# New orders of work for the four engines of a transformer block with two attentions

## What was changed

Only the four strings of ORDER are other. Every generator yields the same steps as before, the letters of each string occur as often, and buffers and semaphore waits are the same; how the steps of different generators interleave on an engine is new.

```diff
 ORDER = {
     "pe": (
-        "aaaaasaasaatstttbtstvtbttvtbbtstbbtvtstbtbtvtstaaataaatvtstaatavtabbtbbtatatvtabbtaatavabbabsbaabbsb"
-        "btbbtvbtaabtsvbbaasatatvtbbatavabbaaabbaabbaabbabbabbaabbsbababsbtsbtbvtstaatvtaatvatbabvaabbabaabab"
+        "aaaaasaasatsattbtbtvtsbbtttvtstbbtbtbvtstaaataaatvstaatatatvtsatattvtbbabbtaatatvtabbtatsvaabbtbsbtv"
+        "bbabtbabtbvbaabasabbaatstaavaabbtaatavabbaabbaabbsbabbbabbtbtbsbbvbaabstbbtsvtaatvtabbtavabbababaaab"
         "bbbbb"),
     "act": (
-        "aaaaaaeaeeeeekeeeeaebkeeecbekecbbbbeekeecbebeekeceeekeceeaeekcaaakcaaaaacaaabbaeabbebbbebbebbbebbeae"
-        "eaaabbaabaabaaababaabbbbaebabbebeeebbeeeaaaabbbb"),
+        "aaaaaaeeeeaeeekeeaebebkecbbeeekebcbebeeekbceeeekceeaeakeceeaekecaaaaaakacaaeceaabbebbebbbbbbbbaabeeb"
+        "aaeeaaaaaaabbaaabbaeebbabbbbbebbbebebeeeaaababbb"),
     "dve": (
-        "aaaammmmarmmmramrmkmrkmkmrmkmrkmrkmbrkbkmmkmbrmkrmkmmkmbrkrmkmmkmrrkmkmakmrmrkakkaaakkaaakaaaaaabaaa"
-        "ammbrbbmbmkrbbbbkrbbbbcrkbbbbbkmmcramrkmrkrcakkcaaababaaabbabaaabaaaabababaaabmbbbbbmbbrbbmmrkbbrmbr"
-        "kmrckrmkmkrckrakckacabaaaabbbbbb"),
+        "aaaammmmarmmrmmrmakrmkmkmrbkrmmbkmkmrrkmkmmbkmrrbkmkmmkmrrmkmakmrkmakrmmkmkrmakraakaaaakaaaakakaaakm"
+        "marbrkmkbmrcbbbkrbbbkbbbcbbbabbbbmmarrkamkmaarcarkakaacaaabaaaaabaaaaabbbmmbrrbkbbkbmbbbbbcbbbrmbbbb"
+        "krmmrkmrckmrkarckkacabaaabbabbbb"),
     "pool": (
-        "lllnlnnnnnnnnnnnnnnnaaaannbnbnbbnnnnaaaabbnbnbnnnnnn"),
+        "lllnnlnnnnnnnnnnnnnnaaaannnnbbbbnnnnaaaannbbnbbnnnnn"),
 }
```

## What the kernel has to compute

```python
mod = (silu(c) @ wmod).reshape(16, 6, 1, 128)          # sa, ca, ga, sb, cb, gb
h = layernorm(x) * (1 + ca) + sa                       # x: 16 samples, 256 tokens, 128 wide
x = x + ga * causal_attention(h, Wq, Wk, Wv, Wo)       # 16 heads, keys 8 wide, values 64 wide
h = layernorm(x) * (1 + cb) + sb
y = h
for l in range(2):
    t = shift_token(y)                                 # half of the channels from the token before
    q, k, v = split(t @ wqkv[l])                       # 8 heads of 64
    q, k = rotary(l2norm(q) * q_scale[l], l2norm(k) * k_scale[l])
    y = y + local_attention(q, k, v) @ wo[l]           # window of 64 tokens, and the one before
    t = layernorm(shift_token(y)) * ln_g[l] + ln_b[l]
    a, g = split(t @ w1[l] + b1[l])
    y = y + (a * gelu(g)) @ w2[l] + b2[l]
x = x + gb * y
```

## The kernel as it stood

| | |
|---|---|
| measured, median of 3 runs | 195.62 us (195.02 to 196.78) |
| profiled execution | 195.6 us |
| its span, slowest core | 193.8 us (all cores 191.2 to 193.8) |
| PE busy | 163.4 us (84%) |
| DVE busy | 134.6 us (69%) |
| ACT busy | 130.0 us (67%) |
| POOL busy | 80.6 us (42%) |
| chain that ended last | PE 51%, DVE 24%, ACT 12%, issue 7%, DMA 3%, POOL 1% |

### Profiler output for the unedited kernel

The page is one execution under the profiler, slowest core; times in us unless marked ns, Lnnn a source line. Parts: engine busy times, 40 slices in busy tenths (PEclk is TensorE's granted clock), DMA queues, the critical chain, the costliest instruction groups (busy, mean ns, idle before and its releaser), DMA issues.

```text
span 193.8 us, 3864 instructions; the slowest of 8 cores (191.2 to 193.8 us)
## 1 busy us (share of the span) xinstructions
PE 163.4 (84%) x1266; PEld 109.4 (56%) x1266; DVE 134.6 (69%) x494; ACT 130.0 (67%) x404; POOL 80.6 (42%) x98
## 2 busy tenths in 40 slices
PE   6699769799999899979695969996799487898863
PEld 4474346555675655754374848653256376677652
DVE  0237773787658556997999774742989999886552
ACT  2335986879796467569941885399686688632863
POOL 0060954616554403672598250000737879440000
PEclk9856957999999999999999999999799969999999
DMA  5998500000000000200020000000020200000000
GB/s 144 265 322 288 194 0 0 0 3 0 0 5 0 0 2 3 54 2 2 3 54 0 3 0 3 0 0 2 2 54 0 56 2 3 2 0 3 0 27 27
DMA packets 2963, 7.39 MB, mean 38 GB/s; under 512 B 512, under 2 KB 1280, under 8 KB 2816
## 3 DMA queue, kind: packets, MB, share of 16 engines
q1 hardware_dynamic: 2656, 6.63, 11.4%
q10 hardware_dynamic: 288, 0.53, 1.2%
HBM read 5.84 MB, written 0.26 MB: 32 GB/s over the span
## 4 chain that ended last, share of the span: by engine, by line
PE 51%; DVE 24%; ACT 12%; issue 7%; DMA 3%; POOL 1%; DVEq 0%; ACTq 0%; POOLq 0%
PE ps_t L435 7%; PE ps_v L455 5%; PE ps_d L555 5%; PE ps_d L538 5%; DVE prob_local L806 4%; PE ps_d L600 4%; DVE probT L826 4%; PE ps_s L404 4%; PE ps_d L521 4%; DMA wmod<-in_wmod 3%; PE ps_v L475 3%; DVE rot L266 2%; PE ps_d L581 2%; DVE rsq L919 2%; ACT prob_causal L633 2%
## 5 line engine op out<-in xcount | busy, mean ns | idle before, releaser
L359 POOL TENSOR_TENSOR rot<-raw,table 128x512 f32<-128x512 f32 x16 | 21.6, 1352 | 40.4 <-DVE raw L929 40.4
L342 POOL TENSOR_TENSOR prob_causal<-prob_causal,inv_causal 128x256 f32<-128x256 f32 (+1 forms) x32 | 25.7, 826 | 24.4 <-DVE inv_causal L833 24.4
L633 ACT ACTIVATE prob_causal<-prob_causal,nmx_causal 128x128 f32<-128x128 f32 x64 | 28.4, 447 | 8.6 <-DVE nmx_causal L791 8.3
L826 DVE COPY probT<-ps_t 128x384 f32<-128x384 f32 (+1 forms) x40 | 24.3, 607 | 11.8 <-PE ps_t L435 11.5
L641 ACT ACTIVATE prob_local<-prob_local,nmx_local 128x128 f32<-128x128 f32 x64 | 24.9, 394 | 8.0 <-DVE nmx_local L806 7.9
L555 PE MATMUL ps_d<-w_qkv,hs 128*128 128x512 f32 x48 | 25.5, 645 | 1.3 <-DVE hs L857 0.6
L348 POOL TENSOR_TENSOR prob_local<-prob_local,inv_local 128x512 f32<-128x512 f32 x16 | 16.7, 1050 | 16.4 <-DVE inv_local L837 16.4
L435 PE MATMUL ps_t<-tables,prob_causal 128*128 128x128 f32 x96 | 18.2, 302 | 2.7 <-DVE probT L826 2.6
L581 PE MATMUL ps_d<-tables,rot 128*128 128x128 f32 x64 | 15.9, 288 | 5.3 <-POOL rot L266 3.3
L435 PEld LDWEIGHTS ps_t<-tables,prob_causal 128*128 128x128 f32 x96 | 11.2, 149 | 13.8 <-issue 11.8
L806 DVE CUSTOM_DVE_ANT_0 prob_local<-ps_s,masks,rn 128x128 f32<-128x128 f32 x64 | 18.3, 345 | 0.3 <-PE ps_s L420 0.2
(11 more groups left out here) (113 smaller groups left out, 364.8 us busy)
## 6 DMA issues: line engine op xcount, KB each, us to landing
w_qkv<-in_wqkv SPq DMA_DIRECT2D x1, 1536.0 KB, 13.9
vl<-vl SPq DMA_DIRECT2D x8, 128.0 KB, 2.3
w<-in_w SPq DMA_DIRECT2D x1, 768.0 KB, 15.9
w_v<-in_wv SPq DMA_DIRECT2D x1, 512.0 KB, 7.9
w_oa<-in_wo_a SPq DMA_DIRECT2D x1, 512.0 KB, 9.4
w_ol<-in_wo_l SPq DMA_DIRECT2D x1, 512.0 KB, 14.8
wmod<-in_wmod ACTq DMA_DIRECT2D x1, 384.0 KB, 6.7
w<-in_w SPq DMA_DIRECT2D x1, 384.0 KB, 15.5
```

The costliest lines, as they stand in the source:

```text
L342: last = nc.gpsimd.tensor_tensor(p, p, inv[0][:, two, t:t + 1].broadcast_to(p.shape), ALU.mult)
L359: nc.gpsimd.tensor_tensor(rot1[s][:, n, :].rearrange("p (a h d) -> p a h d", a=2, d=DH), raw[s][:, n, :].rearrange("p (a h d) -> p a h d", ...
L633: A(p[:, cols], p[:, cols], ACT.Exp, scale=-1.0, bias=nmx[0][:, slot, t:t + 1], accum_out=sums[0][:, slot, t:t + 1]).then_inc(exped, 1)
L826: V_.tensor_copy(probT[m][:, i % NPT[m], :], ps_t[:, 0:n]).then_inc(kept, 1)
```

## Timing with the edit

The kernel now needs 2.7% less time.

| | before | after |
|---|---|---|
| median | 195.44 us (4 runs) | 190.42 us (189.95 to 190.61, 4 runs) |
| ratio | | 0.9728, 95% interval 0.9677 to 0.9779 |
| profiled execution | 195.6 us | 190.49 us |
| span, slowest core | 193.8 us | 188.7 us (all cores 184.9 to 188.7) |

The account below looks back on a forecast made before the run. The prediction took the path to pass from engine to engine, with fixed orders deciding who waits. Its terms, -2.6 - 1.5 + 0.8 + 0.2 = -3.1 us, took 195.6 to 192.5 us, range 188.6 to 196.4.

Parts of the forecast that it names:

- Two table loads go: ACT, a's layer-1 norm leaves the gap between b's Gelu and its preload: two loads of 1.28 us go, 2.6 us gained.
- The stretch between the layers fills: DVE, 130 to 140 us: a's layer-1 attention starts ahead of b's MLP work and fills idle time, 1.5 us gained.
- The preload behind b's last square: ACT, last MLPs: a's preload now stands behind b's square, ahead of b's Ln; 0.8 us lost on the final chain.
- b's extra steps: DVE, after the first layer-1 maximum: sample b has 24 steps in place of 19, 0.2 us lost.
- The clock: PE, 150 to 160 us, granted clock 0.83: waiting at a lower clock was part of the slower case, with 2 us of waits.
- The way to the slower side: b's five postponed DVE steps fall where DVE is full: 3.5 us plus 2 us of waits, 198 us; slower by over 1% 0.16.

## Review

### Why the prediction was right, and which of its terms were not

The forecast was 3.1 us off 195.6, to 192.5 us, in a range from 188.6 to 196.4, faster by over 1% with a chance of 0.62. Measured are 5.0 us, to 190.42 (0.9728 of the kernel before): the direction and the range held, and the gain is 1.6 times the forecast. That the sum came this near is in part luck: the two gains in it, 2.6 and 1.5 us, were too large by 1.7 us together, one term had the wrong sign, and most of what the end gained, 3.0 us, was not in it.

**The main cause.** The gain belongs to the four orders as one schedule: the new one runs sample a further ahead of sample b (30.3 us instead of 20.1 at the residual behind the causal attention, on core 0 of both kernels), so that b's MLP falls between a's projections and a's attention of the next layer, and no long wait of PE is left. Of PE's waits of 3.0, 2.5 and 2.0 us behind 90 us none longer than 1.1 us remains, on the same core. On that core 2.5 of the 4.3 us are idle time of PE that is gone, and 1.8 us are busy time that the same 1266 matmuls no longer take. Two falls of the clock are gone there, and one of them, at 104 us, cost 1.6 us by itself. That it is one schedule is shown by splices of the old orders and the new: the new first half with the old second half is 0.4% slower than the kernel before, the old first half with the new second half is 0.4% slower as well, and the old orders with two loads removed and the new end are 2.7% slower. Each splice also has a seam for which no order was tuned, so they show that the parts don't stand alone, and not what each is worth. That the lead of sample a is what makes the schedule work is read from the traces; no run changed the lead alone.

**Two table loads go, put at 2.6 us: the mechanism was right, the size too large.** In the old order a norm of sample a stood between b's Gelu and the preload behind it, and cost two extra loads of 1.28 us. Without them, and nothing else changed, the kernel took 0.9919 of the time before, that is 1.6 us less. That the loads lay on the chain did not make their full length the price: behind them PE's next wait, for DVE's copy hs, grew from 0.6 to 1.2 us on core 0. The Trainium skill, "ScalarE: Activation LUTs", section "Table sets: the hidden batching unit", counts one load for Ln followed by Exp, since one set holds both. In the old order the trace differs, with a load of 1.28 us before each of the two, and the measurement decides; with the preload put ahead of them it agrees, as both then ran without a further load. The Trainium skill, "ScalarE: Activation LUTs", section "What ACT_TABLE_LOAD costs", has 1283 ns for the load itself, and the trace agrees with 1.28 us.

**The stretch between the layers fills, put at 1.5 us: it fills, but the worth is not shown.** From 130 to 140 us DVE's work rose to 8.82 us of 10, from 6.51 on the same core (from 5.20 on the slowest core before, the row that the forecast used). The new orders with only the old end kept, behind the first maximum of the layer-1 attention, gain 1.2%, 2.4 us; less the 1.6 us of the loads 0.8 us are left for it and for all else ahead of the end. The intervals of the two ratios, 0.9826 to 0.9933 and 0.9897 to 0.9942, overlap, so this rest is not clear of noise. It also takes the loads at the price they have in the old orders, which was not measured in the new ones.

**The preload behind b's last square costs 0.8 us: this step failed, in its sign.** With the preload moved back ahead of the square the new kernel took 191.55 us, 1.3 us more by the ratios, whose intervals overlap, and 0.9 us more by the traces, from the last maximum to the last result on every core. The prediction charged the load to the wait it now stands in (Ln after the square), and did not credit the wait it left: the square was ready while ACT was at a's Gelu. In the new place the load covers the matmul between square and Ln, 0.79 us of idle ACT.

**The end was left out of the sum.** The sum had only the preload's 0.8 us and 0.2 us for b's extra steps there, both as losses. Putting the old order back behind the first layer-1 maximum takes 3.0 of the 5.3 us away that the ratio gives (0.9879 against 0.9728). From that maximum to the end of the span the profiled runs have 50.3 to 50.5 us with the new end on all cores, 51.7 to 51.8 with the old one on five and 53.8 to 53.9 on three. So 1.3 us are the order itself, with the preload's place as 0.9 of them, and 2.1 us are a fall of the clock on three of eight cores, and the metric takes the slowest core.

**The clock was named only as a danger.** In the kernel before every core has a fall behind 90 us, most have two; after the change no core has any in the profiled run. One core of the kernel with only the preload moved back did fall, at 159 us, and lost 1.0 us, so the new orders don't rule falls out. That a fall costs time by itself was shown in the old orders: 72 idle matmuls set into PE's long waits made the kernel 1.0 us faster (ratio 0.9951, interval 0.9918 to 0.9985). The two levels on both sides of these falls, 0.50 and 1.00 of 2.4 GHz, are 1.2 and 2.4 GHz. The Trainium skill, "TensorE: Matmul & The Clock Gate", Part 1, says that the chip gates this clock by how busy the engine has lately been, at half or full rate; by that rule filling a wait with idle matmuls pays, and the run agrees.

**The way to the slower side** (b's postponed work colliding with a full DVE, 198 us) did not come true for the change: from 150 to 160 us DVE was 9.63 us busy (9.69 before), and PE as thin, without a fall of the clock. Its like was seen where the end was new and what went before was old without the two loads: 2.7% slower. There the first layer-1 maximum came at 145.4 us instead of 137.5, and the new end still took 51.2 us. The 0.2 us charged for b's extra steps behind the first layer-1 maximum were not measured by themselves.

The parts, as far as they can be put in a row: loads 1.6, rest of the first and middle parts 0.8, end 3.0, together 5.4 us beside 5.3 by the ratio (0.0272 x 195.4). The row closes because each step is the difference of two kernels in a row from the old one to the new, and not because the parts are independent; the splices show that other rows of the same parts would not.

### What to carry to other kernels

Take and test a found order whole: an order is right for the state in which the other engines arrive, and parts of a good one put into another can cost more than they gain. Read the longest single waits of PE, not only its total idle time, since each can also cost the clock of the matmuls behind it, as here; a few idle matmuls into a free bank are a cheap test of what that is worth. On ACT keep everything that needs a table out of the gap between a Gelu and the preload that follows it, and when a step moves, charge the wait it enters and credit the one it leaves.

### What the runs showed of the hardware that was not expected

The same waits don't cost every core the clock: in the new orders with the old end, three cores fell to 0.50 behind a stretch of PE busy 0.2 to 0.7 us in 2, and cores with a stretch just as thin (0.24 us on core 0) did not fall there. In the first 30 us each core's clock goes its own way too: core 3 of the profiled run after had no fall at all and a span of 184.9 us, where the other seven had 186.2 to 188.7.

A fall does not cost the same everywhere. In the kernel before a fall at 104 us cost 1.6 us (from the second to the third layer-0 context copy 9.7 us on core 0, 8.1 on core 6, which had none there), and one at 137 us 0.6 us, while a fall at 152 us, where DVE was 9.69 us busy of 10, cost nothing: from the first to the last layer-1 maximum 20.3 us on core 0 with it and 20.2 us on core 1 without.
